# Three matrix products of zeros on TensorE between the shared network and the expert slots

**Profile.** The page is one execution under the profiler, slowest core; times in us unless marked ns, Lnnn a source line. Parts: engine busy times, 40 slices in busy tenths (PEclk is TensorE's granted clock), DMA queues, the critical chain, the costliest instruction groups (busy, mean ns, idle before and its releaser), DMA issues.

```text
span 653.7 us, 14829 instructions
## 1 busy us (share of the span) xinstructions
PE 624.1 (95%) x5285; PEld 505.0 (77%) x5285; DVE 460.0 (70%) x1511; ACT 385.5 (59%) x815; POOL 177.0 (27%) x304
## 2 busy tenths in 40 slices
PE   8899999999999999999999999999999998989894
PEld 5688887778888876888887688888875677888772
DVE  5978766768776677787767687876778753666534
ACT  6766655667655567755656776655645213666643
POOL 5121011123101012311011231011226663666650
PEclk9999999999999999999999999999999998999999
DMA  7579991149990013999001210000019212222215
GB/s 154 119 148 165 167 130 30 37 106 171 167 165 13 2 33 89 13 4 4 1 3 34 59 40 1 3 1 1 2 54 346 67 46 66 74 74 75 70 53 177
DMA packets 102696, 48.42 MB, mean 74 GB/s; under 512 B 45008, under 2 KB 95344, under 8 KB 102624
## 3 DMA queue, kind: packets, MB, share of 16 engines
q1 hardware_dynamic: 99264, 42.13, 44.8%
q0 software_dynamic: 2528, 5.22, 2.4%
q10 hardware_dynamic: 832, 0.14, 0.1%
HBM read 14.71 MB, written 24.36 MB: 60 GB/s over the span
## 4 chain that ended last, share of the span: by engine, by line
PE 81%; DVE 6%; ACT 5%; issue 3%; DMA 2%; POOL 1%; DVEq 0%; another core or an unknown queue 0%; POOLq 0%; SPq 0%; ACTq 0%
PE ps_o L1428 19%; PE ps_t L1290 18%; PE ps_s L1394 11%; PE ps_s L1396 10%; PE ps_s L1596 5%; PE ps_s L1495 3%; PE ps_o L1290 2%; PE ps_o L1440 2%; PE ps_o L1585 2%; PE ps_s L1301 2%; PE ps_s L1298 2%; PE ps_t L1509 2%; DVE q_hl L881 1%; ACT k_h L672 1%; DVE w_now L1233 1%
## 5 line engine op out<-in xcount | busy, mean ns | idle before, releaser
L1290 PE MATMUL ps_t<-ident,probs 128*128 128x128 f32 x1104 | 172.8, 273 | 4.4 <-ACT probsT L739 2.0
L1290 PEld LDWEIGHTS ps_t<-ident,probs 128*128 128x128 f32 x1104 | 135.8, 140 | 43.7 <-issue 8.1
L728 ACT ACTIVATE probs<-probs,nmax 128x128 f32<-128x128 f32 (+15 forms) x128 | 153.4, 1199 | 22.9 <-DVE nmax L1063 15.9
L1086 DVE COPY probsT<-ps_t 128x512 f32<-128x512 f32 (+3 forms) x160 | 91.2, 570 | 98.8 <-PE ps_t L1290 97.4
L739 ACT ACTIVATE probsT<-ps_t 128x512 f32<-128x512 f32 (+3 forms) x160 | 89.4, 559 | 97.0 <-PE ps_t L1290 95.8
L1394 PE MATMUL ps_s<-k_h,q_hl 128*128 128x512 f32 (+3 forms) x320 | 141.3, 445 | 0.4 <-DVE q_hl L881 0.4
L1428 PE MATMUL ps_o<-probsT,v_sb 128*64 128x128 f32 x2176 | 140.0, 277 | 0.0
L581 POOL TENSOR_TENSOR rden<-rsum,minus_one 128x2 f32<-128x2 f32 x64 | 44.5, 695 | 346.1 <-ACT probs L728 333.4
L1058 DVE TENSOR_SCALAR_CACHE_REDUCE probs<-ps_s 128x512 f32<-128x512 f32 x192 | 127.8, 686 | 0.3 <-issue 0.3
L1428 PEld LDWEIGHTS ps_o<-probsT,v_sb 128*64 128x64 f32 x2176 | 116.8, 137 | 14.3 <-issue 12.0
L1396 PE MATMUL ps_s<-k_l,q_hl 128*128 128x512 f32 (+3 forms) x320 | 116.8, 366 | 0.0
(11 more groups left out here) (196 smaller groups left out, 742.6 us busy)
## 6 DMA issues: line engine op xcount, KB each, us to landing
x_sorted<-zeros SPq DMA_DIRECT2D x68, 258.0 KB, 8.7
k_h<-k_h SPq DMA_DIRECT2D x32, 128.0 KB, 2.3
k_l<-k_l SPq DMA_DIRECT2D x32, 128.0 KB, 2.3
w_all<-in_L_ffn_W SPq DMA_DIRECT2D x2, 2048.0 KB
xg<-x_sorted SPq DMA_DIRECT2D x47, 65.0 KB
act_s<-y_rows SPq DMA_DIRECT2D x3, 512.0 KB, 6.1
x_acc<-in_L_attn_tokens SPq DMA_DIRECT2D x4, 256.0 KB, 4.4
out<-x_acc SPq DMA_DIRECT2D x3, 256.0 KB, 2.3
```

The lines of the kernel that those rows point to most:

```text
L728: nc.scalar.activation(probs[s % 2][h][:, 0:w], probs[s % 2][h][:, 0:w], ACT.Exp, bias=nmax[:, row], scale=-1.0, accum_out=rsum[:, row]).t ...
L1086: nc.vector.tensor_copy(probsT[s % 2][h][:, c * BT:c * BT + w // P, :].rearrange("p n i -> p (n i)"), ps_t[1][:, 0:w]).then_inc(moved1, 1)
L1290: return nc.tensor.transpose(dst, src, ident[:, :])
```

**Starting point.**

| what | value |
|---|---|
| time, median of 3 runs | 637.64 us (637.5 to 637.99) |
| profiled execution, span from its first to its last instruction | 653.7 us |
| TensorE matmuls, busy | 624.1 us (95%), 5285 instructions |
| VectorE, busy | 460.0 us (70%) |
| ScalarE, busy | 385.5 us (59%) |
| GpSimd, busy | 177.0 us (27%) |
| mean granted TensorE clock over the span | 0.996 |

**Reference program.**

```python
x = layernorm(x + attention(x, ...))                 # 8 heads, causal, rms norm ahead of q, k, v

logits = x @ Wg                                      # 16 experts
_, topi = top_k(logits, 2)
gates = softmax(where(mask(topi), logits, -inf))
for e in range(16):                                  # H = 256
    h = silu(x @ W1[e] + b1[e]) * (x @ W11[e] + b11[e])
    y = y + (h @ W2[e] + b2[e]) * gates[:, e, None]
z = silu(x @ Ws1 + bs1) * (x @ Ws11 + bs11) @ Ws2 + bs2   # the shared network, HS = 512
x = layernorm(x + y + z)
```

**Change tried.** Three products with the identity as one operand and zeros as the other, 512, 512 and 256 columns wide, are put between the last product of the shared network and the first transpose. They write the bank ps_s[2], which the products up of slot 1 write over later. They wait for no semaphore and signal none; nothing reads their result.

```diff
     WARM = 6
     WARM_END = 3
+    WARM_SLOTS = (BANK, BANK, BANK // 2)
...
                 mm.then_inc(down_e, 1)
 
+            for width in WARM_SLOTS:
+                nc.tensor.matmul(ps_s[2][:, 0:width], ident[:, :], zeros[:, 0:width], start=True, stop=True)
             turn_in(0)
             for n in range(SLOTS):
```

**Predicted.** It took the chain of waits to run through TensorE from the first transpose on. Of at most 1.70 us lost to the clock, 0.2 to 0.3 stays hidden; taking 1.35 us as gain, it predicted 636.3 us, range 635.7 to 637.5.

**After the run.** New time over old: 1.0035, so close to no change.

With the three products of zeros the kernel takes 639.64 us (median of 5 runs, 639.47 to 641.32) against 637.64 us before (5 runs, 637.17 to 638.15). The ratio is 1.0035, with a 95% interval of 1.0025 to 1.0046. The profile before is of a slow execution, with a span of 653.7 us, 16 us above the median of the timed runs, while the profiled execution after took 639.64 us and has a span of 637.9 us.

A forecast was written before the change was run, and what follows sets the result against it.

The forecast's parts named there:

- the prediction's first step: Before the first transpose, at 544.77, TensorE idles 2.16 us, and the load of xg, which hangs on the scatters, ends that.
- That the clock falls there: Shortly after the first transpose the granted clock averages 0.83, 0.50, 0.82 over three 2 us stretches; TensorE at 1.2 GHz about 3.4 us.
- The prediction's 1.35 us for such a fall: The gain taken for the first slots if zeros keep the clock at full speed: 1.35 us.
- its own terms, 1.70 us less 0.2 to 0.3: Upper bound of 1.70 us full-speed time lost to the clock; 0.2 to 0.3 lies under waits for ScalarE's copies to xgT.
- That the zeros keep the clock up and pay: With the idleness before the first transpose gone, the clock should stay at 1.00, gaining 1.35 us.
- What the zeros cost: 1,280 columns before the first transpose take about 2.28 us, the idle stretch plus 0.12; the transpose comes at most about 0.1 late.
- That the chain of waits runs through TensorE in the slots: From the first transpose on, the chain runs through TensorE with short ScalarE and VectorE turns, so most lost time is paid.
- The way to the other side: Zeros don't hold the clock, and only delay the first transpose where a timed run's load lands earlier: about 638.2 us.
- Its chance of 0.04 for slower: For the whole kernel: chance 0.04 of slower, against 0.52 faster by over 0.2% and 0.44 within 0.2%.
- That a shift at the first slot lasts to the end: The lead won at the first slots should last to the end, since later waits follow from the slots themselves.

**Why the prediction was wrong.**

**The main cause.** The 2.00 us that the change costs are the time of the zeros themselves, and the prediction's first step is the one that failed. It said that TensorE stands idle for 2.16 us before the first transpose of the expert slots, because the load of xg comes late, and that zeros can fill this time. In an execution of the usual length there is next to no such time. A second profile of the kernel before, of an execution of 637.49 us, shows the load landing by 541.57 and the transpose starting at 541.65, right behind the shared network's last product, which starts at 541.31. Since TensorE takes its instructions in order, the zeros stand in front of a transpose whose data is there: with them it starts 2.15 us after the landing instead of 0.08. The delay is still 1.97 us at GpSimd's last scatter of output rows, and the time is 2.00 us longer. With half the columns the loss was 1.1 us, with twice the columns 4.0 us, and with three products of only 8 columns 0.8 us.

**Where the false gap came from.** The profile of before was of an execution with a span of 653.7 us, while the kernel takes 637.64 us, and none of the 37 timed executions on record of the unchanged kernel took more than 640.1 us. The text ahead of the prediction put the longer span down to the profiler's records. That is wrong: in the seven other profiles, of this kernel and its variants, the span lies 1.7 to 2.4 us below the execution's own time (635.8 against 637.49, 637.9 against 639.64). So that execution was some 18 us longer than its like, and the two numbers stood in one table. Its last scatter of x_sorted started at 540.00, which moved the load behind the shared network:

```profile
538.74 0.96 POOL L609 DMA_INDIRECT x_sorted<-rows,slot  x1 [1.86 <-PE ps_t L1509]
540.00 0.96 POOL L609 DMA_INDIRECT x_sorted<-rows,slot  x1 [0.30 <-issue]
```

In the second profile it started at 537.18:

```profile
537.18 0.96 POOL L609 DMA_INDIRECT x_sorted<-rows,slot  x1 [0.31 <-PE ps_t L1509]
```

By the first transpose it was 3.1 us behind the second profile; most of the rest came in the slots, which followed each other at about 1.83 us (5.5 us for three) instead of 1.45. Most of them kept the usual pace there, and about every third came some 1 us late, with engines standing still for nothing that the profile shows ("issue"):

```profile
559.67 1.06 PE L1596 MATMUL ps_s<-xgT,w_now 128*128 128x128 f32 x8
...
560.52 0.28 ACT L813 ACTIVATE xgT<-ps_t 128x128 f32<-128x128 f32 x1 [0.82 <-issue]
...
562.07 1.13 PE L1596 MATMUL ps_s<-xgT,w_now 128*128 128x128 f32 x8 [0.21 <-DVE w_now L1233]
```

What disturbed it isn't known.

**That the clock falls there: wrong for an execution of the usual length, right as a mechanism.** Without any zeros the second profile has the granted clock at 1.00 from 541 to 551, and the products of the first two slots take 1.16 us each, as they do with zeros. When the scatters were held back so that TensorE really stood idle for 3.21 us, its clock then went to 0.50, the second slot's products took 2.07 us, and by the fourth slot the kernel had lost 1.51 us beyond the later load. The prediction's 1.35 us for such a fall was a fair size, though its own terms, 1.70 us less 0.2 to 0.3, give 1.40 to 1.50. The Trainium skill describes such a case in "TensorE: Matmul & The Clock Gate", section "HAM oscillation — how this bites in real kernels": a wait for a transfer throttles TensorE, so that the work behind it starts slowly. The trace with the gap agrees in part: the clock was at 0.50 from 548 to 550, but the products right behind the 3.21 us still took 1.16 us, and those that took 2.07 us started 2.3 us after the wait had ended.

**That the zeros keep the clock up and pay: the times say so where there is a gap, the trace doesn't.** With the late load, zeros took the kernel from 643.97 to 641.37 us. But the one execution of it with a trace, 643.02 us, had 1.19 us of idleness left behind the zeros, and its clock fell to 0.50. That the others gained by the clock is argued and not shown.

**What the zeros cost: well sized, wrongly hidden.** The prediction took 2.28 us for 1,280 columns from the zeros at the kernel's end; they hold TensorE for 2.15 us on the chain. It hid 2.16 us of its 2.28 in the gap and left the rest out of its sum. In fact 0.12 us was hidden, and the first transpose came 2.03 us later.

**That the chain of waits runs through TensorE in the slots** was read from the same long execution, and it doesn't hold in the others. In the second profile the chain goes over to GpSimd with the first slot's output and then from scatter to scatter, 1.45 us apart:

```profile
546.92 0.73 POOL y_rows L653
...
548.37 0.73 POOL y_rows L653
```

GpSimd has 7% of that chain, against 1% in the profile that the prediction was read from.

**The way to the other side** named the right event, a load that lands earlier in a timed run, but put it at 638.2 us, 0.6 us above before. With the load landing at the end of the last product, nearly the whole of the zeros' time is paid. By the prediction's own price that case is 637.64 + 2.28 = 639.9 us, close to the 639.64 measured. Its chance of 0.04 for slower was far too small, with a span 16 us above the time in view.

**That a shift at the first slot lasts to the end** was right, only with the other sign: 2.03 us at the first transpose, 1.97 us at the last scatter.

**What to carry to other kernels.**

Before a gap in a profile is filled, compare the span of the profiled execution with the timed runs: a span 16 us above the time is a sign that its waits may not be those that are timed, and a second profile settles it. Work put into an in-order engine's queue ahead of a wait is free only as long as the wait lasts in every run; its price if the wait isn't there is nearly its whole duration (here 2.03 of 2.15 us). Where a real gap stood, one fall of the clock cost about 1.5 us, and the zeros brought 2.6 us in the medians, though how is in part open. Only a gap that is there in the timed runs is worth them.

**What was not expected of the hardware.**

Products of 8 columns are not nearly free: three of them, six instructions in the trace, took 0.58 us from the first start to that of the transpose behind them, 0.10 us each, while products of 128 columns follow each other every 0.11 us (eight in 0.90 us in a slot). The weight loads go with them, and the trace shows six loads busy for 0.75 us in that stretch; that the loads set the pace fits this and is not shown. And zeros in a gap don't guarantee the clock: 2.31 us of them and then 1.19 us of idleness were followed by a stretch at 0.50.
